# Attribute transposes one step ahead in the second gather loop of a graph network

## The chip, the cores and the metric

One core of one Trainium2 chip. The metric is the device time of one execution in microseconds; before the change it is 2768.23 us (median of 3 runs, 2767.15 to 2769.56).

## The reference

Four graph layers on 3125 nodes and 100000 edges sorted by target, each followed by a layer normalisation. The change touches the second, whose edge part is this (biases and the mixing behind it are left out):

```python
m = x @ W
ew = edge_attr[:, 3:4]
ea = ew * (edge_attr[:, :3] @ We + be)
h = jnp.concatenate([ew * m[dst], ew * m[src], ea], axis=-1) @ Wpre + bpre
s1 = jax.ops.segment_sum(h, dst, num_segments=n_nodes)
s2 = jax.ops.segment_sum(h * h, dst, num_segments=n_nodes)
mn = jax.ops.segment_min(h, dst, num_segments=n_nodes)
mx = jax.ops.segment_max(h, dst, num_segments=n_nodes)
```

## The kernel before

The edges of this layer are handled in 62 steps of up to 16 slots for 128 nodes, in pairs (`u` = 0, 1) with two buffers each. In a step GpSimd gathers a row of 64 numbers for each slot (`G1`), VectorE adds the node's own part and scales by the edge weight, TensorE transposes the edge attributes (`tp`), ScalarE copies them to SBUF (`eaT`), TensorE multiplies them into `mm`, and VectorE adds `mm` to form `hh` (line 2366). ScalarE then makes squares and the operands of the maxima and minima, 32 small activations; VectorE reduces them one step later. In the first 25 pairs a histogram of edge types runs along (one-hots on VectorE, 16 products a step on TensorE), and in each first step of a pair ScalarE also unpacks a table (lines 1488 to 1490). Each engine does its part of a step in the order of the program, so the copy of step g stands behind all ScalarE work of step g - 1.

Of the kernel before, what the change touches and what calls it, by code (L numbers as in the profile page):

```python
# [28 lines left out]
ACT = mybir.ActivationFunctionType  # L29
# [8 lines left out]
SLOTS = 16  # L38
# [8 lines left out]
HI = 25  # L47
# [14 lines left out]
def build(nc, a, out):  # L62
# [18 lines left out]
    with ExitStack() as ctx:  # L81
# [6 lines left out]
        def at(off, parts, *shape, dt=F32):  # L88
            n = 1
            for s in shape:  # L90
                n *= s
            v = arena[0:parts, off:off + n]
            if dt != F32:
                v = v.bitcast(dt)
            if len(shape) == 2:
                v = v.rearrange("p (a b) -> p a b", b=shape[1])
            if len(shape) == 3:
                v = v.rearrange("p (a b c) -> p a b c", b=shape[1], c=shape[2])
            return v
# [41 lines left out]
        hh = [at(4160 + 4240 * u, P, SLOTS, C) for u in range(2)]  # L141
        hsq = [at(5184 + 4240 * u, P, C, SLOTS) for u in range(2)]
        hmax = [at(6352 + 4240 * u, P, C, SLOTS) for u in range(2)]
        hmin = [at(7376 + 4240 * u, P, C, SLOTS) for u in range(2)]
# [45 lines left out]
        ewm, relation, neg, pos = ([lin[u][:, k] for u in range(2)] for k in (1, 2, 3, 4))  # L190
# [146 lines left out]
        attrsT_full, attrsT_ready, edge_terms = (sem(n) for n in ("attrsT_full", "attrsT_ready", "edge_terms"))  # L337
        lin_ready, lin_out = sem("lin_ready"), [sem(f"lin_out{u}") for u in range(2)]
        index_in, index_used = [sem(f"index_in{u}") for u in range(2)], sem("index_used")
        attrs_in = [sem(f"attrs_in{u}") for u in range(2)]  # L340
# [28 lines left out]
        def aligned(engine, begin, end):  # L369
            return nc.Fori(begin, end, engines=bass.OrderedEngineSet([engine.engine]),  # L370
                           head_slot={engine.engine: 0})
# [7 lines left out]
        TAIL = 4  # L379
        front_pairs = lambda engine: engine.value_load(totI[0:1, 3:4], min_val=HI, max_val=STEPS // 2 - 8)  # L380
# [38 lines left out]
        for p in range((NB + 1) // 2):  # L419
            for turn in range(3):  # L420
                for side in range(min(2, NB - 2 * p)):
                    n = 2 * turn + side
                    k = n % 3 if p < LATE else (6 * (p - LATE) + (n if 2 * p + 1 < NB else turn)) % 5
# [182 lines left out]
        def _(pool):  # L606
# [56 lines left out]
            for b in range(NB):  # L663
                pool.wait_ge(row_index, 1 + sum(end <= b for _, end in ROW_GROUPS))
                gather(dstrow[:, b], dst_rows, SI(0)[:, b:b + 1]).then_inc(row_in[b // 5], 16)
# [136 lines left out]
        def _(pe):  # L802
# [52 lines left out]
            k = ring["tp"]  # L855
# [48 lines left out]
            def count_types(g, half):  # L904
                pe.wait_ge(hist_oh[half], g)
                for j in range(8):
                    last = pe.matmul(hist[:, 0:NB * R], oh_lo[:, half, :, j], oh_hi[half][:, :, j],  # L907
                                     start=False, stop=True, skip_group_check=True)
                last.then_inc(hist_mm[half], 1)
            pe.drain().then_inc(at_full, 1)  # L910
            pairs = pe.value_load(totI[0:1, 0:1], min_val=HI + TAIL, max_val=STEPS // 2 - 8)
# [29 lines left out]
            front = front_pairs(pe)  # L941
# [41 lines left out]
                                   for j, b in enumerate(g)])  # L983


            def step1(k, u, with_hist):
                g = pe.snap(2 * k + u - 1)
                pe.wait_ge(attrs_in[u], 16 * k)
                pe.matmul(tp[0:3 * SLOTS, u, 0:P], eam[u].rearrange("p s k -> p (s k)"), ident[:],
                          start=True, stop=True).then_inc(attrsT_full, 1)  # L990
                pe.wait_ge(attrsT_ready, g)

                pe.wait_ge(h_ready, g)
                for j in range(2):
                    last = pe.matmul(mm[:, j, :], eaT[u], Wslots[:, 8 * j:8 * j + 8].rearrange("p s c -> p (s c)"),  # L995
                                     start=True, stop=True)
                last.then_inc(edge_terms, 1)
                if with_hist:
                    for half in range(2):
                        count_types(g, half)  # L1000

            pe.wait_ge(mm_evac, ring["mm"])
            pe.wait_ge(w_diag, 1)
            pairs = pe.value_load(totI[0:1, 0:1], min_val=HI + TAIL, max_val=STEPS // 2 - 8)
            with aligned(pe, 1, HI + 1) as k:
                for u in range(2):
                    step1(k, u, True)
            with pe.Fori(HI + 1, pairs + 1) as k:
                for u in range(2):
                    step1(k, u, False)  # L1010

            pe.wait_ge(edges_counted, 1)
            pe.matmul(l3[:, 2, 0:1], ones[:], totF[:, 0:1], start=True, stop=True).then_inc(edges_known, 1)
# [277 lines left out]
        def _(act):  # L1291
# [68 lines left out]
            k = 1 + len(PAIRS)  # L1360
# [19 lines left out]
            pairs = act.value_load(totI[0:1, 0:1], min_val=HI + TAIL, max_val=STEPS // 2 - 8)  # L1380
# [44 lines left out]
            front = front_pairs(act)  # L1425
# [56 lines left out]
            pairs = act.value_load(totI[0:1, 0:1], min_val=HI + TAIL, max_val=STEPS // 2 - 8)  # L1482
            def unpack(k):

                act.wait_ge(pack_split, k + 1)
                act.wait_ge(at_stored, 16 * k)
                sums = lambda n: edge_sums[:, n, bass.ds(k - 1, 1)]
                act.activation(a_un3[:, 0], digits_of(even_sb)[:, 0:3], ACT.Copy, accum_out=sums(0))
                act.activation(a_un3[:, 1], digits_of(odd_sb)[:, 0:3], ACT.Copy, accum_out=sums(1))
                act.activation(a_un[:, 6 * GW:], digits_of(top_sb)[:, 0], ACT.Copy, accum_out=sums(2))  # L1490
                act.drain().then_inc(pack_cast, 1)
                act.dma_start(at_tab[bass.ds(k - 1, 1)].rearrange("a p n -> (a p) n"), a_un).then_inc(at_stored, 16)

            def step1(k, u, with_unpack, more=True):
                g = act.snap(2 * k + u - 1)
                act.wait_ge(attrsT_full, g)
                act.activation(eaT[u], tp[0:3 * SLOTS, u, 0:P], ACT.Copy).then_inc(attrsT_ready, 1)  # L1497

                ready = act.snap(g + 1)
                act.wait_ge(h_ready, ready)  # L1500
                act.activation(hsq[u].rearrange("p c s -> p s c"), hh[u], ACT.Square)  # L1501
                for dst, bias in ((hmax[u], neg[u]), (hmin[u], pos[u])):
                    for s in range(SLOTS):
                        last = act.activation(dst[:, :, s], hh[u][:, s], ACT.Identity, bias=bias[:, s:s + 1])  # L1504
                last.then_inc(hmin_ready, 1)
                if more:
                    act.wait_ge(hmin_ready, ready)
                    act.dma_start(lin[u][:, 1:].rearrange("p k s -> p (k s)"),
                                  lin_tab[u][bass.ds(k, 1)].rearrange("a p n -> (a p) n")[:, SLOTS:]).then_inc(
                        attrs_in[u], 16)  # L1510

                if with_unpack:
                    unpack(k)
# [9 lines left out]
            asked()  # L1523
            act.activation(S(LOGD_), S(LOGD_), ACT.Ln, bias=ones[:, 0:1]).then_inc(act_r, 1)
            act.activation(unread[:], epsb[:], ACT.Sqrt)
            with aligned(act, 1, HI + 1) as k:
                for u in range(2):
                    step1(k, u, u == 0)
            front = front_pairs(act)
            with act.Fori(HI + 1, front + 1) as k:  # L1530
                for u in range(2):
                    step1(k, u, False)
            for t in range(2 * TAIL):
                step1(front + 1 + t // 2, t % 2, False, more=t < 2 * TAIL - 2)
            act.wait_ge(at_stored, 16 * (NB + 1))

            def chunk_std(c):
# [1172 lines left out]
```

## Time and profile before

| view | number |
|---|---|
| profiled execution, its span | 2769.7 us, 2767.9 us |
| loop: first and last `hh` addition (line 2366) start | 1307.3 us, 2398.8 us |
| busy share of the span: PE, DVE, ACT, POOL | 49%, 70%, 46%, 64% |
| POOL gathers of `b_tab` (line 637) | 815, 829.7 us, mean 1018 ns |
| idle of VectorE before line 2366, ended by PE `mm` | 88.8 us in 40 of 62 steps |
| idle of VectorE before line 2354, ended by the gathers' DMA | 137.2 us in 33 of 62 steps |
| idle of TensorE before line 995, ended by ACT `eaT` | 316.7 us |

PE is TensorE, DVE VectorE, ACT ScalarE, POOL GpSimd. Busy time leaves out waits, and idle time is put down to whatever ended it. All engines of the loop run at once, so a wait counts for the end only where no other engine is full.

### The profile page before, as it was taken

The numbers are of one execution on the slowest core, as the hardware profiler recorded it, in microseconds if no ns is written. First come the engines' busy times: TensorE is split into PE (matmuls) and PEld (weight loads), VectorE is DVE, ScalarE is ACT, GpSimd is POOL, SyncE is SP. The second block draws the span as 40 slices with busy tenths as digits, with TensorE's granted clock in tenths as the row PEclk, the third lists the DMA queues.
The fourth block names the chain that finished last, engine by engine and source line by source line (L and its number), as shares of the span: only waits on it lengthen the run. The fifth ranks groups of instructions, "written<-read, shape, count | busy, mean of one in ns | idle before, by whom it ended". The sixth has DMA issues, their size and how long they took to land.

```text
span 2767.9 us, 29070 instructions
## 1 busy us (share of the span) xinstructions
PE 1356.2 (49%) x4452; PEld 567.3 (20%) x4458; DVE 1938.3 (70%) x3738; ACT 1271.2 (46%) x3307; POOL 1770.0 (64%) x1793
## 2 busy tenths in 40 slices
PE   4023334434323233436566666666655522269994
PEld 3001111111101011214122122222111100058552
DVE  6846777788656566786777777777766756764376
ACT  2014434444434344343666666666655655542232
POOL 3567777777777777743777777667777777304012
PEclk9986666666656666675555555555555555589996
DMA  6232222222222222221222222222212211018430
GB/s 155 54 88 68 65 69 68 69 69 68 67 69 68 68 71 71 71 56 32 60 60 60 58 59 59 56 55 58 56 47 60 55 30 31 17 60 299 134 110 7
DMA packets 133364, 192.22 MB, mean 69 GB/s; under 512 B 71839, under 2 KB 87668, under 8 KB 133136
## 3 DMA queue, kind: packets, MB, share of 16 engines
q0 software_dynamic: 57424, 91.61, 15.5%
q1 hardware_dynamic: 44580, 63.85, 7.3%
q10 hardware_dynamic: 31293, 36.03, 3.8%
q8 instruction: 23, 0.38, 0.1%
q14 instruction: 44, 0.36, 0.0%
HBM read 148.38 MB, written 39.84 MB: 68 GB/s over the span
## 4 chain that ended last, share of the span: by engine, by line
issue 21%; DVE 19%; PE 17%; POOL 14%; ACT 12%; DMA 8%; DVEq 6%; POOLq 2%; ACTq 1%; SPq 0%
POOL arena L637 13%; ACT arena L1504 8%; DVE arena L2164 5%; DMA arena<-kv_tab,rec 4%; PE mm L995 4%; PE l L887 4%; DVE score L2144 2%; DMA arena<-b_tab,lin 2%; PE hist L1079 2%; DVE red L2176 2%; ACT arena L1501 2%; PE tp L1079 2%; PE mm L827 2%; DVEq L2175 1%; DVE arena L2366 1%
## 5 line engine op out<-in xcount | busy, mean ns | idle before, releaser
L637 POOL DMA_INDIRECT arena<-b_tab,lin x815 | 829.7, 1018 | 297.8 <-issue 264.8
L637 POOL DMA_INDIRECT arena<-kv_tab,rec x815 | 790.3, 970 | 254.3 <-issue 241.0
L887 PE MATMUL l<-arena,identB 128*128 128x512 bf16 x993 | 372.0, 538 | 623.7 <-DVE arena L2164 571.5
L1504 ACT ACTIVATE arena<-arena,lin 128x64 f32<-128x64 f32 x1984 | 481.1, 390 | 0.0
L907 PE MATMUL hist<-arena,oh_lo 125*128 125x225 bf16 x800 | 331.7, 583 | 183.0 <-DVE arena L2134 183.0
L995 PE MATMUL mm<-Wshared,eaT 48*128 48x512 f32 x248 | 234.2, 1097 | 326.8 <-ACT eaT L1497 316.7
L2164 DVE TENSOR_SCALAR arena<-arena,digit 128x512 bf16<-128x512 int16 x744 | 259.5, 416 | 54.9 <-PE l L887 44.4
L1501 ACT ACTIVATE arena<-arena 128x1024 f32<-128x1024 f32 x62 | 122.0, 1969 | 365.7 <-DVE arena L2366 365.7
L887 PEld LDWEIGHTS l<-arena,identB 128*128 128x128 bf16 x996 | 108.0, 124 | 885.4 <-DVE arena L2164 669.0
L2342 DVE TENSOR_REDUCE red<-arena 128x64 f32<-128x1024 f32 x189 | 218.1, 1210 | 0.0
L907 PEld LDWEIGHTS hist<-arena,oh_lo 125*128 125x128 bf16 x800 | 112.0, 146 | 439.9 <-DVE arena L2134 261.5
L1408 ACT ACT_TABLE_LOAD x28 | 35.9, 1283 | 355.2 <-DVEq L2159 355.2
L1417 ACT ACTIVATE arena<-T,digit,negdigit 128x512 bf16<-128x512 f32 x248 | 188.3, 806 | 8.7
L2354 DVE TENSOR_TENSOR arena<-arena 128x1024 f32<-128x1024 f32 x62 | 76.0, 1225 | 153.1 <-DMA arena<-b_tab,lin 137.2
L2141 DVE TENSOR_TENSOR arena<-arena 128x1024 f32<-128x1024 f32 x62 | 76.1, 1227 | 148.1 <-DMA arena<-kv_tab,rec 147.5
L1414 ACT ACTIVATE T<-arena,negcode 128x512 f32<-128x512 int16 x248 | 164.4, 710 | 6.9 <-PE l L887 2.6
L1408 ACT ACTIVATE expd<-score 128x64 f32<-128x64 f32 x62 | 15.9, 256 | 311.9 <-DVEq L2159 311.6
L995 PEld LDWEIGHTS mm<-Wshared,eaT 48*128 48x128 f32 x248 | 72.1, 320 | 417.7 <-ACT eaT L1497 342.8
L2366 DVE TENSOR_TENSOR arena<-arena,mm 128x1024 f32<-128x1024 f32 x62 | 75.7, 1221 | 88.8 <-PE mm L995 88.8
L2176 DVE TENSOR_REDUCE red<-arena 128x68 f32<-128x1088 f32 x62 | 129.6, 2091 | 7.8
L2340 DVE TENSOR_REDUCE red<-arena 128x64 f32<-128x1024 f32 x63 | 123.2, 1956 | 8.5 <-issue 4.9
L2134 DVE TENSOR_TENSOR arena<-arena,hist_code 125x1800 bf16<-125x1800 bf16 x100 | 109.3, 1093 | 0.0
(435 smaller groups left out, 2178.8 us busy)
## 6 DMA issues: line engine op xcount, KB each, us to landing
arena<-at_tab SPq DMA_DIRECT2D x50, 800.0 KB, 4.9
at_tab<-T ACTq DMA_DIRECT2D x25, 800.0 KB, 3.8
arena<-kv_tab,rec POOLq DMA_INDIRECT x815
arena<-b_tab,lin POOLq DMA_INDIRECT x815, 2.5
at_pack<-arena ACTq DMA_DIRECT2D x25, 256.0 KB, 2.3
T<-at_pack SPq DMA_DIRECT2D x25, 256.0 KB, 2.7
lin_tab<-lin ACTq DMA_DIRECT2D x62, 64.0 KB, 1.6
lin<-lin_tab ACTq DMA_DIRECT2D x60, 56.0 KB, 1.8
```

The source lines that it names most:

```text
L637: return pool.indirect_dma_start(dst, None, table, offs(ap=index, axis=0))
L887: last = pe.matmul(l3[:, 0, :], identB[:], hot[:, j], start=False, stop=True, skip_group_check=True)
L907: last = pe.matmul(hist[:, 0:NB * R], oh_lo[:, half, :, j], oh_hi[half][:, :, j], start=False, stop=True, skip_group_check=True)
L995: last = pe.matmul(mm[:, j, :], eaT[u], Wslots[:, 8 * j:8 * j + 8].rearrange("p s c -> p (s c)"), start=True, stop=True)
L1414: act.activation(distance[n], colI, ACT.Abs, bias=negcode[u][:, j + n:j + n + 1])
L1417: last = act.activation(onehotA[:, j + n], distance[n], ACT.Relu, scale=negdigit[u][:, j + n:j + n + 1], bias=digit[u][:, SLOTS - 4 + j + ...
L1501: act.activation(hsq[u].rearrange("p c s -> p s c"), hh[u], ACT.Square)
L1504: last = act.activation(dst[:, :, s], hh[u][:, s], ACT.Identity, bias=bias[:, s:s + 1])
L2164: last = ts(onehot[:, (u + q) % 2, j], colI, G[u][:, s, 2 * C:2 * C + 1], digit[u][:, s:s + 1], op0=ALU.is_equal, op1=ALU.mult)
L2176: red_(red[:, 0:C + HEADS], weighted[u].rearrange("p s c -> p c s"), X_AXIS, ALU.add)
L2340: red_(red[:, 0:C], hh[u].rearrange("p s c -> p c s"), X_AXIS, ALU.add)
L2342: red_(red[:, k * C:(k + 1) * C], t, X_AXIS, op)
```

## The change

TensorE transposes the attributes of the next step behind this step's edge products and ahead of its histogram products; ScalarE copies them between the operands of the maxima and those of the minima. The first transpose and copy stand ahead of the loop, and the last step has none.

```diff
-            def step1(k, u, with_hist):
-                g = pe.snap(2 * k + u - 1)
-                pe.wait_ge(attrs_in[u], 16 * k)
+            def transpose_attrs(u, landed):
+                pe.wait_ge(attrs_in[u], landed)
                 pe.matmul(tp[0:3 * SLOTS, u, 0:P], eam[u].rearrange("p s k -> p (s k)"), ident[:],
                           start=True, stop=True).then_inc(attrsT_full, 1)
+
+            def step1(k, u, with_hist, last_step=False):
+                g = pe.snap(2 * k + u - 1)
                 pe.wait_ge(attrsT_ready, g)
-
                 pe.wait_ge(h_ready, g)
                 for j in range(2):
                     last = pe.matmul(mm[:, j, :], eaT[u], Wslots[:, 8 * j:8 * j + 8].rearrange("p s c -> p (s c)"),
                                      start=True, stop=True)
                 last.then_inc(edge_terms, 1)
+                if not last_step:
+                    transpose_attrs(1 - u, 16 * (k + u))
                 if with_hist:
                     for half in range(2):
                         count_types(g, half)
...
+            transpose_attrs(0, 16)
             with aligned(pe, 1, HI + 1) as k:
                 for u in range(2):
                     step1(k, u, True)
-            with pe.Fori(HI + 1, pairs + 1) as k:
+            with pe.Fori(HI + 1, pairs) as k:
                 for u in range(2):
                     step1(k, u, False)
+            front = front_pairs(pe)
+            for u in range(2):
+                step1(front + TAIL, u, False, last_step=u == 1)
...
-            def step1(k, u, with_unpack, more=True):
-                g = act.snap(2 * k + u - 1)
-                act.wait_ge(attrsT_full, g)
+            def copy_attrs(u):
                 act.activation(eaT[u], tp[0:3 * SLOTS, u, 0:P], ACT.Copy).then_inc(attrsT_ready, 1)
 
-                ready = act.snap(g + 1)
+            def step1(k, u, with_unpack, more=True, last_step=False):
+                ready = act.snap(2 * k + u)
                 act.wait_ge(h_ready, ready)
                 act.activation(hsq[u].rearrange("p c s -> p s c"), hh[u], ACT.Square)
-                for dst, bias in ((hmax[u], neg[u]), (hmin[u], pos[u])):
-                    for s in range(SLOTS):
-                        last = act.activation(dst[:, :, s], hh[u][:, s], ACT.Identity, bias=bias[:, s:s + 1])
+                for s in range(SLOTS):
+                    act.activation(hmax[u][:, :, s], hh[u][:, s], ACT.Identity, bias=neg[u][:, s:s + 1])
+                if not last_step:
+                    act.wait_ge(attrsT_full, ready)
+                    copy_attrs(1 - u)
+                for s in range(SLOTS):
+                    last = act.activation(hmin[u][:, :, s], hh[u][:, s], ACT.Identity, bias=pos[u][:, s:s + 1])
                 last.then_inc(hmin_ready, 1)
...
+            act.wait_ge(attrsT_full, 1)
+            copy_attrs(0)
             with aligned(act, 1, HI + 1) as k:
                 for u in range(2):
                     step1(k, u, u == 0)
```

## Rows read from the trace of the kernel before

**Rows 1.** Timeline: start, duration, engine, line, operation, [idle before it <- what ended it].

```profile
1826.84 1.22 DVE L2366 TENSOR_TENSOR arena<-arena,mm 128x1024 f32<-128x1024 f32 x1 [4.05 <-PE mm L995]
...
1838.36 0.27 ACT L1497 ACTIVATE eaT<-tp 48x128 f32<-48x128 f32 x1 [0.71 <-ACT arena L1504]
...
1842.49 1.22 DVE L2366 TENSOR_TENSOR arena<-arena,mm 128x1024 f32<-128x1024 f32 x1 [0.83 <-PE mm L995]
...
2384.08 1.22 DVE L2366 TENSOR_TENSOR arena<-arena,mm 128x1024 f32<-128x1024 f32 x1 [3.77 <-PE mm L995]
...
2398.80 1.22 DVE L2366 TENSOR_TENSOR arena<-arena,mm 128x1024 f32<-128x1024 f32 x1 [3.50 <-PE mm L995]
```

**Rows 2.** Windows, the gathers of line 637: stretch, length, busy (count), clock, DMA.

```profile
1700.00:1800.00 100.00, 71.43 (x69) 0.50 0.22 58
...
1800.00:1900.00 100.00, 65.26 (x64) 0.50 0.21 57
...
2100.00:2200.00 100.00, 76.79 (x77) 0.50 0.21 51
```

More of the change, by code:

```diff
@@ L1533, in _ @@
             for t in range(2 * TAIL):
-                step1(front + 1 + t // 2, t % 2, False, more=t < 2 * TAIL - 2)
+                step1(front + 1 + t // 2, t % 2, False, more=t < 2 * TAIL - 2, last_step=t == 2 * TAIL - 1)
             act.wait_ge(at_stored, 16 * (NB + 1))
```

## The prediction

> **What bounds the loop.** Each of the 62 steps ends with VectorE adding the edge products (line 2366). Before the change those products come late: ScalarE copies the transposed attributes at 1838.36 us, after all its maxima and minima of the previous step, and only then can TensorE multiply; VectorE waited 4.05 us in the step after an unpacking and 0.83 us in the next [rows 1]. The page adds up such waits to 88.8 us. But VectorE is not the only limit: GpSimd has to issue 815 gathers. From 2100 to 2200 us 77 of them at 76.79 us leave 0.30 us a gather and nothing else, so GpSimd is full there; only from 1700 to 1900 us does it stand idle, (28.57 - 69 x 0.30) + (34.74 - 64 x 0.30) = 23.4 us [rows 2].
>
> **What moves.** The copy goes into the previous step's ScalarE work, so the products start as soon as the accumulator's banks are read and the histogram's products are done, ahead of VectorE's need. No work is added. A step lasting 15.65 us becomes 14.8 us (15.65 - 0.83), a pair of them 35.33 - 4.88 = 30.45 us [rows 1].
>
> **The sum.** Where GpSimd is full, VectorE only waits for rows instead. I credit GpSimd's 23.4 us idle [rows 2], less about 2 us that stays, and the end, where the gathers are over and the last two steps wait 3.77 and 3.50 us for products [rows 1]: 21.4 + 7.3 = 28.7 us, 2768.2 - 28.7 = 2739.5 us.
>
> **The other side.** The transposition now stands ahead of the histogram and waits for the attributes' load; if that lands late, the histogram and the next products slip by about 1 us in 50 steps, and with the gain in the middle lost the time would be 2780 us.
>
> I predict 2739 us, range 2730 to 2752; faster 0.93, the same 0.05, slower 0.02.

## The result and the profile after

The changed kernel takes 2726.43 us (median of 4 runs, 2725.77 to 2728.91) against 2768.89 us before: ratio 0.9846, 95% interval 0.9833 to 0.9858, 42.5 us less. The forecast of 2739 us had the direction right; the time lies below its range of 2730 to 2752 us.

From the waits of the changed kernel, between 1290 and 2410 us (engine, line <- what it waited for: total us, times, longest):

```profile
PE hist L907 <- DVE arena L2146: 330.4, 50, 10.2
POOL arena L637 <- issue: 231.7, 757, 0.8
DVE arena L2366 <- DMA arena<-b_tab,lin: 197.9, 57, 6.8
...
PEld tp L988 <- DMA lin<-lin_tab: 111.8, 60, 4.0
...
POOL arena L637 <- DMA arena<-b_tab,lin: 16.5, 54, 0.3
```

The row addition is now at line 2366 and the addition of the products at line 2378. No wait of VectorE for the edge products is left: 88.8 us in 40 steps before, none after. VectorE's wait for gathered rows grew from 137.2 to 197.9 us, so most of the time that it gained it now spends waiting for GpSimd. GpSimd's longest wait is 0.8 us. In the same window of the kernel before it had also waited for VectorE, which frees a row buffer only after its row addition of the step (line 2357):

```profile
POOL arena L637 <- DVEq L2357: 19.9, 5, 5.5
```

VectorE's late steps thus reached GpSimd through the buffers; this wait is gone.

From the windows of the gathers, the same two stretches as in [rows 2] before, and from the page's groups the gathers of the whole run:

```profile
1700.00:1800.00 100.00, 77.14 (x76) 0.50 0.22 63
1800.00:1900.00 100.00, 77.45 (x75) 0.50 0.22 61
```

```profile
L637 POOL DMA_INDIRECT arena<-b_tab,lin x815 | 816.1, 1001 | 276.9 <-issue 260.5
```

The stretches in which GpSimd had 23.4 us to spare are full: 22.86 us beside 76 gathers and 22.55 us beside 75 are again 0.30 us each. But the same 815 gathers also take less themselves, 816.1 instead of 829.7 us, 13.6 us less, for which the prediction had no term.

The time between the traces (2767.9 - 2724.5 = 43.4 us of span) is found at three places. First and last gather and last addition of the products, before and after:

```profile
1283.91 1.82 POOL L637 DMA_INDIRECT arena<-b_tab,lin  x1 [25.17 <-issue]
...
2385.38 0.94 POOL L637 DMA_INDIRECT arena<-b_tab,lin  x1 [0.30 <-issue]
...
2398.80 1.22 DVE L2366 TENSOR_TENSOR arena<-arena,mm 128x1024 f32<-128x1024 f32 x1 [3.50 <-PE mm L995]
```

```profile
1284.69 0.97 POOL L637 DMA_INDIRECT arena<-b_tab,lin  x1 [27.88 <-issue]
...
2348.97 0.94 POOL L637 DMA_INDIRECT arena<-b_tab,lin  x1 [0.30 <-issue]
...
2355.59 1.21 DVE L2378 TENSOR_TENSOR arena<-arena,mm 128x1024 f32<-128x1024 f32 x1
```

From the first gather's start to the last one's end the kernel before needs 1102.4 us (1283.91 to 2386.32) and the changed one 1065.2 us (1284.69 to 2349.91): 37.2 us less, of which 13.6 us are busy time and 23.6 us idle time. From the last gather's end to the last addition of the products it is 12.5 against 5.7 us, 6.8 us less. The gathers start 0.8 us later, and the rest of the program is the same within 0.2 us.

A step of the changed kernel, from its timeline near 1830 us:

```profile
1816.71 1.23 DVE L2366 TENSOR_TENSOR arena<-arena 128x1024 f32<-128x1024 f32 x1 [0.40 <-issue]
...
1827.07 0.27 ACT L1502 ACTIVATE eaT<-tp 48x128 f32<-48x128 f32 x1
1827.23 3.98 ACT L1514 ACTIVATE arena<-arena,lin 128x64 f32<-128x64 f32 x16
...
1829.70 3.78 PE L996 MATMUL mm<-Wshared,eaT 48*128 48x512 f32 x4
...
1831.43 1.23 DVE L2366 TENSOR_TENSOR arena<-arena 128x1024 f32<-128x1024 f32 x1 [0.68 <-issue]
...
1835.00 1.22 DVE L2378 TENSOR_TENSOR arena<-arena,mm 128x1024 f32<-128x1024 f32 x1
```

The products begin at 1829.70 us behind the histogram and end at 1833.48 us, 1.5 us before VectorE adds them. From one row addition to the next it is 14.72 us here; the forecast for this step was 14.8 us.

### The profile page after: what moved, and what is told of

It reads as the page before. It is cut to its first block, busy times and chain, and to the rows that moved or that the text cites. A ratio compares the mean times of both kernels' runs of the same rounds, so it can differ in the third digit from the quotient of the medians.

```text
span 2724.5 us, 29101 instructions
## 1 busy us (share of the span) xinstructions
PE 1365.2 (50%) x4452; PEld 574.4 (21%) x4458; DVE 1936.4 (71%) x3738; ACT 1265.2 (46%) x3307; POOL 1754.9 (64%) x1793
## 4 chain that ended last, share of the span: by engine, by line
issue 28%; POOL 20%; DVE 18%; PE 13%; DMA 10%; DVEq 6%; POOLq 3%; ACT 1%; SPq 0%; ACTq 0%
POOL arena L637 19%; DVE arena L2176 5%; DMA arena<-b_tab,lin 5%; DMA arena<-kv_tab,rec 4%; PE l L887 4%; DVE score L2156 2%; PE hist L1086 2%; DVE red L2188 2%; PE mm L827 2%; PE tp L1086 2%; DVEq L2187 1%; PE l L1086 1%; POOL own_tab L640 1%; DVEq L2067 1%; POOLq L743 1%
## 5 line engine op out<-in xcount | busy, mean ns | idle before, releaser
L637 POOL DMA_INDIRECT arena<-b_tab,lin x815 | 816.1, 1001 | 276.9 <-issue 260.5
L907 PE MATMUL hist<-arena,oh_lo 125*128 125x225 bf16 x800 | 331.8, 583 | 330.4 <-DVE arena L2146 330.4
L1514 ACT ACTIVATE arena<-arena,lin 128x64 f32<-128x64 f32 x992 | 246.3, 396 | 0.0
L1509 ACT ACTIVATE arena<-arena,lin 128x64 f32<-128x64 f32 x992 | 244.6, 396 | 0.0
L907 PEld LDWEIGHTS hist<-arena,oh_lo 125*128 125x128 bf16 x800 | 111.8, 146 | 530.3 <-DVE arena L2146 351.7
L2366 DVE TENSOR_TENSOR arena<-arena 128x1024 f32<-128x1024 f32 x62 | 76.4, 1232 | 200.4 <-DMA arena<-b_tab,lin 197.9
```

The costliest lines, as they stand in the source:

```text
L637: return pool.indirect_dma_start(dst, None, table, offs(ap=index, axis=0))
L1509: act.activation(hmax[u][:, :, s], hh[u][:, s], ACT.Identity, bias=neg[u][:, s:s + 1])
L1514: last = act.activation(hmin[u][:, :, s], hh[u][:, s], ACT.Identity, bias=pos[u][:, s:s + 1])
```

## What held the gathers up

The timeline of the kernel before shows it, in the stretch from step 12 to step 24 (counted from 1), where VectorE never waited for rows:

```profile
1676.85 0.94 POOL L637 DMA_INDIRECT arena<-b_tab,lin  x1 [0.30 <-issue]
...
1677.95 1.23 DVE L2354 TENSOR_TENSOR arena<-arena 128x1024 f32<-128x1024 f32 x1 [0.40 <-issue]
1678.09 1.90 POOL L637 DMA_INDIRECT arena<-b_tab,lin  x1 [0.30 <-issue]
...
1679.30 1.23 DVE L2358 TENSOR_TENSOR arena<-arena,lin 128x1024 f32<-128x1024 f32 x1
1680.30 1.05 POOL L637 DMA_INDIRECT arena<-b_tab,lin  x1 [0.31 <-issue]
```

and that of the changed kernel at the same place:

```profile
1678.46 0.94 POOL L637 DMA_INDIRECT arena<-b_tab,lin  x1 [0.30 <-DMA arena<-b_tab,lin]
1678.49 1.23 DVE L2366 TENSOR_TENSOR arena<-arena 128x1024 f32<-128x1024 f32 x1 [1.56 <-DMA arena<-b_tab,lin]
...
1679.70 0.94 POOL L637 DMA_INDIRECT arena<-b_tab,lin  x1 [0.30 <-issue]
1679.85 1.23 DVE L2370 TENSOR_TENSOR arena<-arena,lin 128x1024 f32<-128x1024 f32 x1
1680.95 0.94 POOL L637 DMA_INDIRECT arena<-b_tab,lin  x1 [0.30 <-issue]
```

Before, a gather begins 0.14 us into VectorE's row addition and lasts 1.90 us: it ends 0.81 us after the addition does. After, the row addition begins when the rows land, and the next gathers begin 0.03 us ahead of it and at its very end (0.02 us before it), ahead of the scaling: 0.94 us each. The addition of the products, with one of its inputs in PSUM, does not hold a gather up: in the changed kernel one that begins 0.13 us into the addition at 1835.00 us takes 0.94 us, and none of the 61 that begin during it takes more than 0.95 us.

```profile
1835.13 0.94 POOL L637 DMA_INDIRECT arena<-b_tab,lin  x1 [0.30 <-issue]
```

With every gather put beside the VectorE instruction that ran during it, what the gathers took above 0.943 us each (the length of an undisturbed one) goes from 61.4 to 47.9 us; in those beside the row addition and the scaling it goes from 25.9 to 11.4 us, in those beside the one-hots from 31.4 to 33.1 us. In steps 12 to 24 alone those beside the row addition and the scaling go from 10.9 to 0.7 us: before, in each of these 13 steps a gather began either 0.14 to 0.17 us or 0.60 to 0.63 us into the row addition and took 1.88 to 1.91 us or 1.41 to 1.44 us.

## Experiments

The first four ran on one chip, where the kernel before took 2772.95 us. The change's own ratio, 0.9846, makes 2730.2 us there (an estimate; the interval of the ratio gives 2726.6 to 2733.6 us), and that is the base for them.

**The copy put back (ScalarE's half undone).**

```diff
             def step1(k, u, with_unpack, more=True, last_step=False):
+                act.wait_ge(attrsT_full, act.snap(2 * k + u - 1))
+                copy_attrs(u)
                 ready = act.snap(2 * k + u)
...
-                if not last_step:
-                    act.wait_ge(attrsT_full, ready)
-                    copy_attrs(1 - u)
...
-            act.wait_ge(attrsT_full, 1)
-            copy_attrs(0)
```

> The changed kernel with ScalarE's copy of the transposed attributes put back to the head of its own step, behind the minima, the load and the unpacking of the step before; TensorE's transposes stay ahead of the histogram. Theory (the place of the copy is what counts): VectorE waits for the edge products again, 85 to 95 us in about 40 steps, the gathers are back at 825 to 833 us with 20 to 25 us more idle time, and the time is 2768 us within 4. Rival (the early transposes bring the gain): 2726 to 2735 us and hardly a wait for the products.

Measured: 2773.47 us, ratio 1.0001 (0.9992 to 1.0011). The time expected in microseconds was that of another chip; the ratio, the waits and the gathers came as expected. Its wait for the products, and its gathers on the page:

```profile
DVE arena L2375 <- PE mm L996: 89.1, 40, 4.1
```

```profile
L637 POOL DMA_INDIRECT arena<-b_tab,lin x815 | 829.9, 1018 | 298.0 <-issue 267.1
```

All of the gain is gone, with the transposes still ahead of the histogram: the gathers take 829.9 us again, GpSimd's idle time is back (298.0 us against 297.8 us before, with 19.9 us in 5 places for VectorE's row buffers as before), and the last addition of the products starts 12.5 us after the last gather's end.

**The copy alone (TensorE's half undone).** `step1` of TensorE and its loops are those of the kernel before:

```diff
-            def transpose_attrs(u, landed):
-                pe.wait_ge(attrs_in[u], landed)
+            def step1(k, u, with_hist):
+                g = pe.snap(2 * k + u - 1)
+                pe.wait_ge(attrs_in[u], 16 * k)
                 pe.matmul(tp[0:3 * SLOTS, u, 0:P], eam[u].rearrange("p s k -> p (s k)"), ident[:],
                           start=True, stop=True).then_inc(attrsT_full, 1)
-
-            def step1(k, u, with_hist, last_step=False):
-                g = pe.snap(2 * k + u - 1)
                 pe.wait_ge(attrsT_ready, g)
...
-                if not last_step:
-                    transpose_attrs(1 - u, 16 * (k + u))
...
```

> The copy between maxima and minima as in the changed kernel, with TensorE's transposes back at the head of their step, behind the histogram's products. Theory (only the place of the copy counts): ScalarE waits some 3 us in the middle of a step for the transpose, which it can spare, the products still come before VectorE needs them, and the time is 2726 to 2732 us. Rival (the transposes have to go ahead too): ScalarE falls behind in the steps with an unpacking, the products come late again, VectorE waits over 30 us for them and the time is over 2740 us.

Measured: 2730.46 us, ratio 0.9846 (0.9829 to 0.9862), that of the whole change. ScalarE waits in the middle of its step, and VectorE doesn't feel it:

```profile
DVE arena L2359 <- DMA arena<-b_tab,lin: 200.9, 57, 7.0
...
ACT eaT L1495 <- PE tp L989: 133.3, 50, 3.2
```

No wait of VectorE for the edge products (`mm`, line 995) is in its list. The place of the copy carries the change; the earlier transposes only spare ScalarE 133.3 us of waiting, for which it had the time.

**A short delay between landing and row addition.** It leaves the products in time and moves only the phase, that is, when the row addition starts against the gathers:

```diff
                 wait_rows(LOOP1, u)
+                red_(rel_sum[:, 0:1], aR.rearrange("p b c -> p (b c)")[:, 0:512], X_AXIS, ALU.add)
                 tt(h, G1[u], aR[:, bass.ds(blk, 1), :].to_broadcast([P, SLOTS, C]), ALU.add)
```

> The changed kernel with an extra VectorE reduction over 512 numbers, estimated at 0.6 us, between the landing of a step's rows and the row addition; it adds work and leaves the output alone. Theory (VectorE's two-tensor operations hold up a gather that begins during one, so the phase of the row addition against the gathers counts): a gather that now begins about 0.1 us before the addition begins 0.7 us before it, and the next one falls 0.6 us into it, where the kernel before showed 1.43 us instead of 0.94. About 0.55 us in each of some 45 steps that wait for rows: the gathers' busy time rises from 816 to about 840 us, the time from 2726 to about 2750 us. Rival (the phase does not matter, the gathers were shorter for another reason): VectorE waits 198 us for rows and takes most of the 62 x 0.6 us from that wait; gathers 816 us within 4, time 2726 to 2736 us.

Measured: 2749.81 us, ratio 0.9915 (0.9898 to 0.9931), 19.6 us above the base. From its page, and its timeline in step 16 (row addition at line 2367):

```profile
L637 POOL DMA_INDIRECT arena<-b_tab,lin x815 | 836.8, 1027 | 276.9 <-issue 265.9
```

```profile
1576.04 1.22 DVE L2367 TENSOR_TENSOR arena<-arena 128x1024 f32<-128x1024 f32 x1
```

```profile
1576.68 1.38 POOL L637 DMA_INDIRECT arena<-b_tab,lin  x1 [0.30 <-issue]
1578.37 1.05 POOL L637 DMA_INDIRECT arena<-b_tab,lin  x1 [0.30 <-issue]
```

The gathers take 20.7 us more and GpSimd idles exactly as long as in the changed kernel (276.9 us), so the added time is the gathers' own. The time rose by 19.6 us and not by the 24 us expected; that the 2750 us came out even so is due to this chip, on which the base is about 4 us higher. The reduction itself holds nothing up: the 36 gathers that begin during it take 0.94 or 0.95 us.

**A delay of about one cadence.** The cadence is the 1.25 us from one gather's start to the next one's (0.94 us and 0.30 us between two). The same edit with 1056 numbers.

> As the run with 512 numbers, with a reduction over 1056 numbers, estimated at 1.2 us, about one gather's cadence of 1.25 us. Theory: the phase returns to where the changed kernel has it, so the gathers' busy time is 814 to 824 us, well under the run with the half delay, although VectorE does twice the extra work; the time rises only by what GpSimd idles in the stretch where VectorE's steps are the longer ones, some 15 steps x 0.7 us: about 2737 us, below the run with the half delay. Rival (VectorE's added work counts, not its phase): the time rises with the delay, twice as far as in the run with the half delay or more, and the gathers' busy time is the same in both.

Measured: 2768.28 us, ratio 0.9988 (0.9979 to 0.9998), 38.1 us above the base. This expectation missed: the time rose twice as far as with the short delay, as the rival had it. The rival's reason does not fit either, as it wanted the gathers unchanged from the short delay, and they took 17.3 us more; GpSimd's idle time stayed where it was:

```profile
L637 POOL DMA_INDIRECT arena<-b_tab,lin x815 | 854.1, 1048 | 276.9 <-issue 262.8
```

Two steps of its timeline tell why:

```profile
1459.25 1.22 DVE L2367 TENSOR_TENSOR arena<-arena 128x1024 f32<-128x1024 f32 x1
1459.32 1.97 POOL L637 DMA_INDIRECT arena<-b_tab,lin  x1 [0.30 <-issue]
...
1600.95 1.28 DVE L2367 TENSOR_TENSOR arena<-arena 128x1024 f32<-128x1024 f32 x1
1600.98 0.94 POOL L637 DMA_INDIRECT arena<-b_tab,lin  x1 [0.30 <-issue]
```

The delay fell just short of a full cadence: the addition starts 1.16 to 1.18 us after the reduction, the gathers 1.25 us apart. The gather that should have begun ahead of the addition begins, in 34 of the 62 steps, 0.06 to 0.18 us into it, the dearest place seen: 1.97 us at 0.07 us, 0.94 us at 0.03 us. If so, a longer delay has to be cheaper.

**A longer delay still.** The same edit with 1250 numbers, on a chip where the kernel before took 2777.02 us (base 0.9846 x 2777.02 = 2734.3 us, an estimate as above).

> As the run with 1056 numbers, with a reduction over 1250, some 0.2 us longer: between 512 and 1056 numbers the gather moved from 0.61 or so to 0.07 us behind the begin of the row addition, so with 1250 it begins some 0.1 us ahead of it, where the changed kernel shows 0.94 us. Theory (a gather that begins over some 0.05 us into the addition waits for its end, one that begins ahead of it does not): though VectorE works 12 us more than with 1056 numbers, the gathers' busy time falls from 854 to 816 to 826 us, and the time from 0.998 of the kernel before to 0.985 to 0.992, what GpSimd idles in the steps that VectorE limits coming on top of the gathers. Rival (the time rises with VectorE's added work): another 6 us above the run with 1056 numbers, 1.000 of the kernel before or more, and gathers of 850 us or more.

Measured: 2743.5 us, ratio 0.988 (0.9864 to 0.9897), 9.2 us above the base. Its delay and gathers on the page:

```profile
L637 POOL DMA_INDIRECT arena<-b_tab,lin x815 | 824.9, 1012 | 278.4 <-issue 264.2
...
L2366 DVE TENSOR_REDUCE rel_sum<-arena 128x1 f32<-128x1250 f32 x62 | 90.2, 1455 | 129.3 <-DMA arena<-b_tab,lin 122.2
```

With 42.5, 77.7 and 90.2 us of work put into VectorE the kernel lost 19.6, 38.1 and 9.2 us, and the gathers grew by 20.7, 38.0 and 8.8 us. VectorE's load does not explain that order; the place where a gather meets the row addition does.

## Why the forecast had the direction and missed the size

**The main cause.** The kernel became 42.5 us faster because ScalarE now copies the transposed attributes in the middle of the step before, so that the edge products are ready before VectorE asks for them. VectorE's waits for them, 88.8 us in 40 of 62 steps, are gone. Of the 43.4 us by which the profiled span fell, 23.6 us are GpSimd's idle time between gathers, 13.6 us the gathers' own time and 6.8 us the end of the loop, less 0.8 us by which the gathers start later. With only the copy put back the kernel took 2773.47 us beside 2772.95 us for the kernel before, and the waits were 89.1 us; with only the copy moved and the transposes left where they were it took 2730.46 us, 0.9846 of the kernel before, as the whole change does. The transposes ahead of the histogram bring nothing that these runs could measure.

**The limit was read rightly.** The prediction said that GpSimd's gathers, not VectorE, set the pace where they are full, and credited GpSimd's idle time instead of VectorE's 88.8 us. The traces bear it out: before, GpSimd had waited 19.9 us for VectorE to free row buffers, and none after; its idle time in the loop fell by 23.6 us (the prediction counted 23.4 us to be had), while VectorE's wait for rows rose from 137.2 to 197.9 us.

**The idle time that was to stay.** The forecast left about 2 us of GpSimd's idle time standing. Nothing stayed: from 1700 to 1900 us GpSimd is full, 0.30 us between two gathers and no more.

**The end.** 7.3 us were forecast for the waits of 3.77 and 3.50 us in the last two steps, and the stretch from the last gather to the last addition of the products lost 6.8 us (12.5 to 5.7 us). The forecast took the gathers to be over by then; the first of the two waits ended at 2384.08 us, 2.2 us before the last gather did. It counted even so, as VectorE's last row addition then waited for no rows (idle 0.40 us) and after the change waits 2.25 us for them.

**The step that failed** is the sum's silent assumption that 815 gathers cost the same before and after; no term stood for them. They took 829.7 us before and 816.1 us after, 13.6 of the 14.7 us by which the profiled span fell further (43.4 us) than the 28.7 us forecast. (The 2 us that did not stay make up the rest, less what the end and the later start cost.) A gather alone takes 0.94 us. One that begins 0.06 us or more into VectorE's row addition or scaling ends no sooner than 0.8 us after that instruction does: it took 1.90 us when it began 0.14 us into the addition. In steps 12 to 24 before the change VectorE's step was set by the late products, not by the rows, and in each of them a gather began 0.14 to 0.17 or 0.60 to 0.63 us into the row addition and took 1.9 or 1.4 us. After it, the row addition waits for the landing of its rows in 57 of 62 steps, and in 48 of the 62 a gather begins between 0.2 us ahead of it and 0.03 us into it, which leaves that gather at 0.94 or 0.95 us; the next one begins about where it ends. In those 13 steps the gathers beside row addition and scaling took 10.9 us above 0.943 us each before and 0.7 us after. The price was to be seen in the page before: a mean of 1018 ns for an instruction whose undisturbed length is 0.94 us.

**How it was shown.** A VectorE reduction put between the landing and the row addition leaves the products in time and shifts only the phase. With reductions over 512, 1056 and 1250 numbers (0.69, 1.25 and 1.46 us) the gathers took 836.8, 854.1 and 824.9 us, against 816.1 us without, and the kernel lost 19.6, 38.1 and 9.2 us against the changed kernel's time, scaled to the chips of these runs. The longest delay is the cheapest, and the loss follows the gathers, not the 42.5, 77.7 and 90.2 us of added VectorE work. The gathers that begin during the reductions themselves take 0.94 or 0.95 us in all three runs. The middle run was first expected to be near the good phase and was at the worst one, with a gather 0.06 to 0.18 us behind the begin of the addition in 34 steps; the longest was then made to go past it.

**What the gather may be waiting for.** A gather begun 0.14 us into the row addition, both of whose inputs lie in SBUF, took 1.90 us; one begun 0.13 us into the addition of the products, with one input in PSUM, took 0.94 us; a gather's row numbers lie in SBUF. The Trainium skill (SBUF — State Buffer, section "Who interferes with whom") says that VectorE and GpSimd share a pair of SBUF ports, and that a VectorE instruction with two SBUF inputs contends with a GpSimd instruction that reads SBUF. The trace agrees with that in these two gathers. That it is this port and not another resource that the gather waits for is the Trainium skill's statement; the runs show only the length of the wait and when it arises.

**The danger that did not come.** The forecast's other side, 2780 us, was a histogram held up by the transposes that now stand ahead of it. The transposes do wait for the attributes' load, 111.8 us in 60 steps, but the histogram's products wait 330.4 us for VectorE's one-hots behind them, and VectorE waits for none of it.

## What to carry to other kernels

When an engine that issues gathers is the limit, read its mean time per instruction against the shortest: what lies between is a cost that a change elsewhere can add or take away, here from 816 to 854 us for the same 815 gathers. Even in the changed kernel 47.9 us of it is left, 33.1 us beside the one-hots. A change that alters what starts an engine's instruction, a landing instead of a late product, also alters what it runs beside. And of a wait that is to be removed only the part counts in which the limiting engine was idle as well: 23.6 of 88.8 us here, beside the end of the loop.

## What had not been expected of the hardware

- Whether a gather is held up turns on a few hundredths of a microsecond: begun 0.03 us into the row addition it took 0.94 us, begun 0.07 us into it 1.97 us, in the same run (1056 numbers reduced). In the run with 1250 numbers one begun 0.03 us into it took 2.00 us, so the border lies about there.
- A gather begun 0.14 us into a 1.23 us addition takes twice as long, while the addition hardly pays: it took 1.21 to 1.28 us in every run, and the longest where a gather began within 0.03 us of its start. A gather of 0.94 us begun 0.03 us ahead of it left it at 1.23 us.
- More VectorE work made the kernel faster: 1250 numbers reduced instead of 1056 in each step took the time from 0.9988 to 0.988 of the kernel before.
